# Edge sums over nodes on TensorE: made for every group on its own, or for two groups together in every second step

## What was changed

The sums over nodes of groups g-3 and g-2 are made together at the end of every odd step, where before each step made those of group g-2. The even group's go to `ps_s`, the odd group's to a part of the bank `ps_e`, which took the features of odd groups before; the features of all groups now go through `ps_x`, and so wait for the copy of the group just before. The halves `vals_hi`, `vals_lo` and the 0/1 matrices `leave` have three slots in place of two. VectorE adds up group g-4 in step g, in place of g-3. The tile `splace_i` goes; its content, before the loop, stands in a key buffer.

```diff
--- before.py
+++ after.py
@@ -151,7 +151,6 @@
         sign_sum = sb("sign_sum", [P, BUCKETS], F32)
         count = sb("count", [P, BLOCKS], F32)
         count_q = sb("count_q", [P, P], F32)
-        splace_i = sb("splace_i", [P, T], I32)
         pad_key = sb("pad_key", [P, P], I32)
         pad_act = sb("pad_act", [P, P], F32)
         row_i = sb("row_i", [P, 2], I32)
@@ -179,9 +178,9 @@
         scaled = sb("scaled", [P, TILES, VALS + HEADS], F32)
         beta = sb("beta", [P, 2, TILES, VALS + HEADS], F32)
         vals = sb("vals", [P, 2, TILES, VCOLS], F32)
-        vals_hi = sb("vals_hi", [P, 2, TILES, VCOLS], F32R)
-        vals_lo = sb("vals_lo", [P, 2, TILES, VCOLS], F32R)
-        leave = sb("leave", [P, 2, TILES, P], F32R)
+        vals_hi = sb("vals_hi", [P, 3, TILES, VCOLS], F32R)
+        vals_lo = sb("vals_lo", [P, 3, TILES, VCOLS], F32R)
+        leave = sb("leave", [P, 3, TILES, P], F32R)
 
 
         sign_out = [place_t[:, :, :].rearrange("p b t -> p (b t)"),
@@ -198,7 +197,7 @@
         ps_e = ps("ps_e", [P, 512])
 
 
-        ps_f = [ps_x, ps_e[:, :].rearrange("p (a g) -> p a g", a=2)]
+        ps_sums = [ps_s, ps_e[:, 0:VCOLS]]
         ps_pos = ps_s_bank[:, P:P + 64]
         ps_a_flat = [ps_a[c][:, :, :].rearrange("p a g -> p (a g)") for c in range(PAIRS)]
         ps_x_flat = ps_x[:, :, :].rearrange("p a g -> p (a g)")
@@ -551,20 +550,20 @@
                 act.wait_ge(s_l1, g * PAIRS + c + 1)
                 act.activation(hid_hi[:, s, c, :, :], ps_a[c][:, :, :], ACT.Relu).then_inc(s_hids, 1)
 
-            def copy_feat(g, s, f):
+            def copy_feat(g, f):
                 act.wait_ge(s_x, g + 1)
-                act.activation(feat[:, f, 0:2, :], ps_f[s][:, :, :], ACT.Copy)
+                act.activation(feat[:, f, 0:2, :], ps_x[:, :, :], ACT.Copy)
                 for part in range(2):
                     half = slice(part * D, (part + 1) * D)
-                    last = act.activation(feat[half, f, 2, :], ps_f[s][half, part, :], ACT.Copy)
+                    last = act.activation(feat[half, f, 2, :], ps_x[half, part, :], ACT.Copy)
                 last.then_inc(s_feat, 1)
 
-            def high(g, s):
+            def high(g, s, q):
 
                 act.wait_ge(s_weighed, g + 1)
-                if not (fixed(g) and g < 2):
-                    act.wait_ge(s_seg, g - 1)
-                act.activation(vals_hi[:, s, :, :], vals[:, s, :, :], ACT.Copy).then_inc(s_high, 1)
+                if not (fixed(g) and g < 3):
+                    act.wait_ge(s_seg, g - 2)
+                act.activation(vals_hi[:, q, :, :], vals[:, s, :, :], ACT.Copy).then_inc(s_high, 1)
 
             def exponentials(g, s):
                 act.wait_ge(s_beta, g + 1)
@@ -580,11 +579,11 @@
                 if more:
                     relu(g + 1, 1 - s, 0)
                 if not (fixed(g) and g < 2):
-                    high(g - 2, s)
+                    high(g - 2, s, (u - 2) % 3)
                 if not (fixed(g) and g < 1):
                     exponentials(g - 1, 1 - s)
                 if not (fixed(g) and g + 2 >= GROUPS):
-                    copy_feat(g + 2, s, (u + 2) % 3)
+                    copy_feat(g + 2, (u + 2) % 3)
                 if more:
                     relu(g + 1, 1 - s, 1)
                     relu(g + 1, 1 - s, 2)
@@ -594,8 +593,8 @@
                 act.activation(scaled[:, :, :], ps_b[:, :, 0:VALS + HEADS], ACT.Copy,
                                scale=NEG_SLOPE).then_inc(s_scaled, 1)
 
-            copy_feat(0, 0, 0)
-            copy_feat(1, 1, 1)
+            copy_feat(0, 0)
+            copy_feat(1, 1)
             for c in range(PAIRS):
                 relu(0, 0, c)
             for g in HEAD:
@@ -605,9 +604,9 @@
                     step(index(i, u), u)
             for g in TAIL:
                 step(g, g % SLOTS)
-            high(GROUPS - 2, 0)
+            high(GROUPS - 2, 0, (GROUPS - 2) % 3)
             exponentials(GROUPS - 1, 1)
-            high(GROUPS - 1, 1)
+            high(GROUPS - 1, 1, (GROUPS - 1) % 3)
 
         @block.vector
         def _(dve):
@@ -892,9 +891,9 @@
                 settle()
                 dve.tensor_scalar(sdst[:, a:z], key_i[1 - k][:, a:z], (1 << PLACE_BIT) - 1, None,
                                   ALU.bitwise_and).then_inc(s_sdst, 1)
-                link(dve.tensor_scalar(splace_i[:, a:z], key_i[1 - k][:, a:z], PLACE_BIT, 255,
+                link(dve.tensor_scalar(key_i[k][:, a:z], key_i[1 - k][:, a:z], PLACE_BIT, 255,
                                        ALU.logical_shift_right, ALU.bitwise_and))
-                dve.tensor_copy(splace[:, a:z], splace_i[:, a:z]).then_inc(s_splace, 1)
+                dve.tensor_copy(splace[:, a:z], key_i[k][:, a:z]).then_inc(s_splace, 1)
 
             def compare(g, i, u):
 
@@ -911,14 +910,14 @@
                                          hid_hi[:, s, c, :, :].rearrange("p a g -> p (a g)"),
                                          ALU.max, ALU.subtract).then_inc(s_hid, 1)
 
-            def add_up(g, blk):
+            def add_up(g, s, blk):
                 dve.wait_ge(s_seg, g + 1)
                 if fixed(g) and g < 1:
                     dve.wait_ge(s_clear, 1)
                 else:
                     dve.wait_ge(s_acc, g)
                 row = acc[:, bass.ds(blk, 1), :].rearrange("p b r -> p (b r)")
-                dve.tensor_tensor(row, row, ps_s[:, 0:VROW], ALU.add).then_inc(s_acc, 1)
+                dve.tensor_tensor(row, row, ps_sums[s][:, 0:VROW], ALU.add).then_inc(s_acc, 1)
 
             def weights(g, s, u):
 
@@ -929,19 +928,19 @@
                                   rows[:, u, :, D:HROW].to_broadcast([P, TILES, HEADS]),
                                   ALU.mult).then_inc(s_wgt, 1)
 
-            def low(g, s):
+            def low(g, s, q):
 
                 dve.wait_ge(s_high, g + 1)
-                if not (fixed(g) and g < 2):
-                    dve.wait_ge(s_seg, g - 1)
-                dve.tensor_tensor(vals_lo[:, s, :, :], vals[:, s, :, :], vals_hi[:, s, :, :].bitcast(F32),
+                if not (fixed(g) and g < 3):
+                    dve.wait_ge(s_seg, g - 2)
+                dve.tensor_tensor(vals_lo[:, q, :, :], vals[:, s, :, :], vals_hi[:, q, :, :].bitcast(F32),
                                   ALU.subtract).then_inc(s_vals, 1)
 
-            def leaving(g, s):
-
-                if not (fixed(g) and g < 2):
-                    dve.wait_ge(s_seg, g - 1)
-                dve.tensor_tensor(leave[:, s, :, :], iota_row[:, :].unsqueeze(1).to_broadcast([P, TILES, P]),
+            def leaving(g, q):
+
+                if not (fixed(g) and g < 3):
+                    dve.wait_ge(s_seg, g - 2)
+                dve.tensor_tensor(leave[:, q, :, :], iota_row[:, :].unsqueeze(1).to_broadcast([P, TILES, P]),
                                   splace[:, bass.ds(g * TILES, TILES)].unsqueeze(2).to_broadcast([P, TILES, P]),
                                   ALU.is_equal).then_inc(s_leave, 1)
 
@@ -960,18 +959,18 @@
                 begun = not (fixed(g) and g < 1)
                 if begun:
                     leaky(g - 1, 1 - s)
-                if not (fixed(g) and g < 3):
-
-                    blk = dve.value_load(blk_row[0:1, bass.ds(g - 3, 1)], min_val=0, max_val=BLOCKS)
+                if not (fixed(g) and g < 4):
+
+                    blk = dve.value_load(blk_row[0:1, bass.ds(g - 4, 1)], min_val=0, max_val=BLOCKS)
                 if not (fixed(g) and g + 3 >= GROUPS):
                     compare(g + 3, i + (u + 3) // SLOTS, (u + 3) % SLOTS)
-                if not (fixed(g) and g < 3):
-                    add_up(g - 3, blk)
+                if not (fixed(g) and g < 4):
+                    add_up(g - 4, s, blk)
                 if not (fixed(g) and g < 2):
-                    low(g - 2, s)
+                    low(g - 2, s, (u - 2) % 3)
                 if begun:
                     weights(g - 1, 1 - s, (u - 1) % SLOTS)
-                    leaving(g - 1, 1 - s)
+                    leaving(g - 1, (u - 1) % 3)
                 if not (fixed(g) and g + 1 >= GROUPS):
                     for c in range(PAIRS):
                         relu_low(g + 1, 1 - s, c)
@@ -988,15 +987,16 @@
             for g in TAIL:
                 step(g // SLOTS, g % SLOTS)
             g = GROUPS - 1
-            blks = [dve.value_load(blk_row[0:1, n:n + 1], min_val=0, max_val=BLOCKS) for n in (g - 2, g - 1, g)]
+            blks = [dve.value_load(blk_row[0:1, n:n + 1], min_val=0, max_val=BLOCKS) for n in range(g - 3, g + 1)]
             leaky(g, 1)
-            add_up(g - 2, blks[0])
-            low(g - 1, 0)
-            leaving(g, 1)
+            add_up(g - 3, 0, blks[0])
+            add_up(g - 2, 1, blks[1])
+            low(g - 1, 0, (g - 1) % 3)
             weights(g, 1, g % SLOTS)
-            low(g, 1)
-            add_up(g - 1, blks[1])
-            add_up(g, blks[2])
+            leaving(g, g % 3)
+            low(g, 1, g % 3)
```

(30 more changed lines are left out.)

## The computation

```python
def _L0_gnn_ref(x, edge_index, pos, gate_w1, gate_w2, msg_w1, msg_w2):
    row, col = (edge_index[0], edge_index[1])
    e = jnp.concatenate([x[row], x[col]], axis=-1)
    g1 = _lrelu(jnp.einsum('ef,hgf->heg', e, gate_w1))      # 4 heads x 64
    alpha = _lrelu(jnp.einsum('heg,hog->heo', g1, gate_w2))
    w_edge = pos[col][None, :, None]
    a = w_edge * jnp.exp(alpha)
    seg = lambda t: jax.ops.segment_sum(t, row, num_segments=N_NODES)
    rowsum = jax.vmap(seg)(a)
    inv = 1.0 / rowsum + 1e-16
    alpha_n = a * inv[:, row]
    m1 = _lrelu(jnp.einsum('ef,hgf->heg', e, msg_w1))       # 4 heads x 128
    beta = _lrelu(jnp.einsum('heg,hog->heo', m1, msg_w2))   # 4 heads x 64
    out_h = jax.vmap(seg)(alpha_n * beta)
    return jnp.mean(out_h, axis=0)
...
h = jnp.maximum(_layernorm(x, axis=-1), 0.0)
x = x + _L0_gnn_ref(h, edge_index, node_vec, ...)
```

## Baseline

| | before |
|---|---|
| median time of 3 runs | 4079.0 us (4078.93 to 4079.66) |
| the profiled execution's own time | 4080.44 us |
| span of the profiled execution | 4078.7 us |
| mean granted TensorE clock | 0.958 |
| TensorE busy (matmuls) | 3689.9 us, 90% |
| VectorE busy | 3834.5 us, 94% |
| ScalarE busy | 3531.1 us, 87% |
| GpSimd busy | 3024.7 us, 74% |
| 1500 to 2500 us: PE, DVE, ACT, POOL busy | 1000.00, 952.00, 926.41, 837.03 us |

### Profiler output for the unedited kernel

The page is one execution under the profiler, slowest core; times in us unless marked ns, Lnnn a source line. Parts: engine busy times, 40 slices in busy tenths (PEclk is TensorE's granted clock), DMA queues, the critical chain, the costliest instruction groups (busy, mean ns, idle before and its releaser), DMA issues.

```text
span 4078.7 us, 165736 instructions
## 1 busy us (share of the span) xinstructions
PE 3689.9 (90%) x52731; PEld 3389.6 (83%) x52731; DVE 3834.5 (94%) x8147; ACT 3531.1 (87%) x7926; POOL 3024.7 (74%) x3344
## 2 busy tenths in 40 slices
PE   1211999999999999999999999999999999999995
PEld 0211899999999999999999999999999999999994
DVE  8999799999999999999999999999999999999998
ACT  8432899999999999999999999999999999999994
POOL 0000788888888888888888888888888888888883
PEclk9555999999999999999999999999999999999997
DMA  1030222222222222222222222222222222222232
GB/s 37 0 29 10 46 38 38 38 38 38 38 38 39 38 39 37 39 37 39 37 39 38 39 38 38 38 38 38 38 38 38 38 38 38 38 38 38 38 38 27
DMA packets 324385, 147.40 MB, mean 36 GB/s; under 512 B 187705, under 2 KB 297474, under 8 KB 324354
## 3 DMA queue, kind: packets, MB, share of 16 engines
q0 software_dynamic: 53248, 55.48, 11.8%
q1 hardware_dynamic: 270786, 91.55, 10.6%
q10 hardware_dynamic: 320, 0.00, 0.0%
HBM read 140.92 MB, written 5.33 MB: 36 GB/s over the span
## 4 chain that ended last, share of the span: by engine, by line
PE 90%; DVE 7%; ACT 2%; issue 0%; DMA 0%; POOL 0%; POOLq 0%; DVEq 0%; SPq 0%; ACTq 0%
PE ps_b L1124 14%; PE ps_a L1105 13%; PE ps_a L1106 13%; PE ps_a L1107 13%; PE ps_s L1151 7%; PE ps_b L1113 5%; PE ps_s L1152 5%; PE ps_b L1115 5%; PE ps_b L1114 5%; PE ps_b L1132 4%; DVE key L683 3%; DVE key L684 3%; PE ps_e L1092 1%; PE ps_x L1092 1%; PE ps_x L1094 1%; PE ps_a L1062 1%
## 5 line engine op out<-in xcount | busy, mean ns | idle before, releaser
L428 POOL DMA_INDIRECT rows<-node_d,idx x1664 | 1635.9, 983 | 403.8 <-issue 392.5
L910 DVE SCALAR_TENSOR_TENSOR hid_lo<-ps_a,hid_hi 128x512 f16<-128x512 f32 x2496 | 1637.8, 684 | 151.3 <-ACT hid_hi L552 151.3
L552 ACT ACTIVATE hid_hi<-ps_a 128x512 f16<-128x512 f32 x2496 | 1399.8, 595 | 256.9 <-PE ps_a L1107 234.9
L1105 PE MATMUL ps_a<-feat,w_src 128*128 128x256 f16 x4992 | 1362.3, 273 | 1.0 <-DVE hid_lo L910 0.9
L1106 PE MATMUL ps_a<-feat,w_dst 128*128 128x256 f16 x4992 | 1362.3, 273 | 0.0
L1107 PE MATMUL ps_a<-feat,w_lo 128*128 128x256 f16 x4992 | 1362.3, 273 | 0.0
L435 POOL TENSOR_TENSOR vals<-beta,vals 128x512 f32<-128x512 f32 x832 | 958.8, 1152 | 204.1 <-DVE vals L928 116.3
L419 POOL COPY idx<-sdst 128x2 int32 (+1 forms) x832 | 426.0, 512 | 358.3 <-DVE sdst L893 353.6
L1115 PE MATMUL ps_b<-w_hi,hid_lo 128*128 128x64 f16 x6656 | 668.4, 193 | 0.0
L1114 PE MATMUL ps_b<-w_lo,hid_hi 128*128 128x64 f16 x6656 | 667.7, 193 | 0.0
L1113 PE MATMUL ps_b<-w_hi,hid_hi 128*128 128x64 f16 x6656 | 667.0, 192 | 0.0
(11 more groups left out here) (196 smaller groups left out, 7878.1 us busy)
## 6 DMA issues: line engine op xcount, KB each, us to landing
place_bc<-place_d SPq DMA_DIRECT2D x832, 64.0 KB
rows<-node_d,idx POOLq DMA_INDIRECT x1664, 2.8
hblk<-hsrc_d SPq DMA_DIRECT2D x832, 32.0 KB
node_d<-node SPq DMA_DIRECT2D x1, 1625.0 KB, 21.0
hsrc_d<-node SPq DMA_DIRECT2D x2, 800.0 KB, 20.8
out_dram<-xc SPq DMA_DIRECT2D x1, 1536.0 KB
splace<-in_src_dram SPq DMA_DIRECT2D x1, 768.0 KB
sdst<-in_dst_dram SPq DMA_DIRECT2D x1, 768.0 KB
```

Source lines behind the costliest of these rows:

```text
L428: pool.indirect_dma_start(out=rows[:, u, t, :], out_offset=None, in_=node_d, in_offset=bass.IndirectOffsetOnAxis(ap=idx[:, u, t:t + 1], ax ...
L552: act.activation(hid_hi[:, s, c, :, :], ps_a[c][:, :, :], ACT.Relu).then_inc(s_hids, 1)
L910: dve.scalar_tensor_tensor(hid_lo[:, s, c, :, :].rearrange("p a g -> p (a g)"), ps_a_flat[c], 0.0, hid_hi[:, s, c, :, :].rearrange("p a g ...
L1105: pe.matmul(o, w1_src[:, 2 * c + k, :], feat[:, f, 0, :], start=True, stop=False)
```

## Forecast, written ahead of the run

The prediction took TensorE to set the pace in the main loop. A 0.20 us stall less 0.09 us saved, times 416 pairs, gave +46 us against 4079 us; it predicted 4122 us, 80% range 4055 to 4160.

## Measured

The edit cost 2.2% of the run time.

The kernel with paired sums takes 4168.1 us (median of 4 runs, 4165.78 to 4168.67), against 4079.0 us before in the same comparison: ratio 1.0217, 95% interval 1.0205 to 1.023. It is 89 us slower. The prediction said 4122 us, with a range of 4055 to 4160 us: it had the direction right and the loss too small, and 4168 lies above its range.

The account below looks back on a forecast made before the run.

Parts of the forecast that it names:

- TensorE sets the pace, and the first sum is dear: Main loop: TensorE matmuls back to back, about 4.34 us per group; first sum takes 0.20 us, the next 0.12 us.
- The saving of 0.09 us per pair of groups: Sums on TensorE: pairing drops one of two 32-bit weight-load extras, some 0.09 us per two groups, 37 us at most.
- The 0.02 us supposed at the change back to 16 bits: TensorE after the sums: perhaps 0.02 us more saved per pair, beside the extra 0.08 us.
- The wait at the second layer-1 bank: Odd step's layer 1: starts 0.57 us sooner against some 0.37 us of slack, so 0.20 us of TensorE idle.
- way to a faster kernel: VectorE and ScalarE catch up in the longer step, slack just enough: 4079 - 31 = 4048 us; faster by over 0.2%: chance 0.20.
- ScalarE can't be earlier: ScalarE waits 0.28 us for the first layer-1 bank, then works through its step without a gap.
- The third bank and the wait of layer 2 (for beta), covered by the stall: Odd step on TensorE: the third bank and the wait for beta are covered by the 0.20 us stall.
- No cost from three slots and the single feature bank: Three slots for halves and matrices, and one feature bank copied some 0.2 us before need, expected to cost nothing.

## Afterwards

### Why the prediction had the direction right and the size too small

**The main cause.** The paired kernel is 89 us slower because the step that follows a step without sums starts 0.57 us sooner, and TensorE then waits 0.30 us for its layer-1 PSUM banks, which ScalarE and VectorE have not emptied yet: 0.26 us for the second bank and 0.04 us for the first, in each of 416 pairs of steps. That is 125 us lost. The pairing saves 0.08 us per pair, 33 us. The difference, 92 us, is what was measured within 3 us. With the pairing alone undone the kernel took 4076.4 us; with the pairing kept and 0.76 us of copies a step left out on ScalarE, ahead of the second bank's relu, it took 4058.6 us, while the kernel before without the same copies took 4079.3 us; with the sums of even groups left out of the paired kernel, so that nothing was paired but the rhythm stayed uneven, the gap ahead of the second bank was still there and the time was 3965.6 us, as a wait of 0.30 us gives.

**TensorE sets the pace, and the first sum is dear: right.** In the kernel before TensorE was busy through all of 1000 us of the main loop. Of a group's four matmuls for the sums the first started 0.20 us before the second, and the others 0.12 us before theirs. In the paired kernel the second group's first matmul took 0.12 us. The extra is paid once on entering the 32-bit matmuls. That it is the weight load is an inference that no run tested. The trace shows 0.19 us for such a load (of the 0/1 matrix, an fp32r tile) and 0.10 us for a 16-bit one, and 64-column matmuls that start every 0.03 us ahead of it:

```profile
2403.36 0.10 PEld L1115 LDWEIGHTS ps_b<-w_hi,hid_lo 128*128 128x128 f16 x1
2403.39 0.19 PEld L1151 LDWEIGHTS ps_s<-vals_hi,leave 128*128 128x128 f32 x1
```

**The saving of 0.09 us per pair of groups: nearly right.** It measured 0.08 us (1.06 us for the pair of sums against 2 x 0.57). The 0.02 us supposed at the change back to 16 bits added nothing that starts to two decimals can show.

**The wait at the second layer-1 bank: the right place, the wrong size, and this is the step that failed.** The prediction had 0.37 us of slack there, from the end of VectorE's operation on the bank (its first of two, taken to end at 2402.43) to TensorE's start on it (2402.80), and so 0.57 - 0.37 = 0.20 us of wait. Two things were wrong with it. VectorE's two operations stood as one row of 1.29 us, and half of it is not the end of the first, as they overlap: one alone takes 0.70 us in the chain after the change, so from 2401.77 the end is 2402.47. And TensorE does not start when VectorE ends: where it did wait, VectorE ended at 2409.37 (2408.67 and 0.70) and the matmul started at 2409.42, 0.05 us later. From VectorE's start to TensorE's that is 0.75 us, and it was 0.75 again, 2400.57 to 2401.32, in the run without the even groups' sums. The usable slack was thus 1.03 - 0.75 = 0.28 us (1.03 is 2401.77 to 2402.80), and the wait 0.57 - 0.28 = 0.29 us. The slack was read in an even step and the wait came in an odd one, but before the change the two are alike there: from the start of the second bank's relu to TensorE's start on the bank it was 1.66 us in the even step (2401.14 to 2402.80) and 1.67 in the odd one (2405.47 to 2407.14). What came is 0.26 + 0.04 = 0.30, 0.10 us more than the 0.20 forecast. Times 416 it is 42 us, and 43 us were missing from the sum (89 measured, 46 forecast); the saving, over-read by 0.01 us per pair, is another 4 us and within what starts of two decimals can tell. The wait of 0.04 us for the first bank was in no step of the prediction. It added nothing to the loss, since by the trace ScalarE's chain fixes when the second bank comes free: without the first wait TensorE would stand 0.04 us longer at the second.

**The sums beside it.** 416 x (0.20 - 0.09) = 46 us on 4079 is 4125 us, and the forecast said 4122. The forecast's way to a faster kernel, 4048 us, takes off 31 us, where 416 x 0.09 would be 37 and the measured 0.08 gives 33. Neither slip matters next to the 43 us.

**ScalarE can't be earlier: right.** Its first relu of the even step again began 1.08 us after the step, and 2.48 us later (before: 2.47) it reached the second bank. Both VectorE and ScalarE grew idler (93% and 90% busy in the loop, from 95% and 93%), but their spare time lay ahead of the first bank's relu (0.80 us) and of the low half of the values (0.45 us), and not where it was needed. So the prediction's way to a faster kernel, that they catch up in the longer step, failed on the position of the slack and not on its amount.

**The third bank and the wait of layer 2 (for beta), covered by the stall: right.** Once TensorE has the second bank, the matmuls of the odd step have no further gap, and the step is 4.07 us: the 3.76 of an even step and the two waits.

**No cost from three slots and the single feature bank: right.** With the pairing undone and all of that kept, the ratio to the kernel before was 0.9994 (0.9985 to 1.0004). That run has an even rhythm; in the paired kernel the trace shows it for the feature bank: its copy ended at 2408.02, and the odd step's feature matmul started at 2408.24, 0.03 us behind the last of layer 2, without a wait.

A reader can also be misled by the share of busy time. TensorE stands at 990 of 1000 us after the change, though it loses 0.30 us of every 8.89 us, over 30 of 1000. A matmul shown as 0.27 us holds the engine for 0.11 us, so the first 0.16 us of every gap are hidden under the last matmul's bar; only about 0.09 us per pair appears as idle (10 us in 1000, at 113 pairs). The distance between starts shows the whole.

The Trainium skill, page "Perfetto Trace Analysis", section "Optimization Strategy", reads the same gap repeating on the engine that should be full as a possible sign of too few buffers. This trace has such a gap, 113 times in 1000 us at the same instruction, and what it waits for is a PSUM bank; whether a fourth layer-1 bank would close it was not tried.

### What to carry to other kernels

Work moved so that one step is long and the next short keeps its sum, but a hand-over across the short step comes under pressure by the difference: compare the 0.57 us moved with the smallest slack of any buffer's return, and expect the excess as idle time. Measure that slack from the last instruction's own end, not from a share of a merged row, and take off the time from that end to the start of a waiting instruction (0.05 us here); with a slack of a third of a microsecond the two together, 0.09 us, nearly doubled the loss, from the 46 us forecast to 89. Spare time on the other engines helps only if it lies between the event that starts their work and the return of the buffer.

### What the runs showed of the hardware that was not expected

- From the end of VectorE's operation to the start of a TensorE matmul that waits for it: about 0.05 us (2409.37 to 2409.42), when the prediction had counted none.
- ScalarE made lighter by 0.76 us per step was worth 109 us in the paired schedule (4168.1 to 4058.6 us) and nothing in the other (4079.3 against 4078.7 us), though it had been 90% busy in the first and 93% in the second.
